# Projection stage: first projection ahead of both halves of the heads' products, first convolution ahead of both additions

### Which function is being tuned?

```python
proj = einsum('bld,pd->blp', hidden_states, in_proj_w)
gate, hbc, dt = proj[..., :I], proj[..., I:I + CONV_DIM], proj[..., -H:]
for k in range(K):                       # K = 4, causal
    conv = conv + pad[:, k:k + L, :] * conv_weight[:, k]
xBC = silu(conv)                         # x, B, C
# scan over L = 64: state = state * dA_t + dtx_t * B_t; y_t = state . C_t
y = ys + x * D
yn = y * rsqrt(mean(y * y over a group) + EPS) * norm_weight * silu(gate)
out = einsum('bli,di->bld', yn, out_proj_w)
```

### What was edited?

In each turn TensorE does the first projection before the first half of the heads' products, so that both halves stand behind it side by side. VectorE does the convolution of the first tile before both additions instead of between them. The end of the stage, behind the last turn, is as before.

```diff
         def c_pe_turn(pe, g, j, par):
             it = g * TILES + j * 2 + par
-            heads_out(pe, it, 0)
             pe.wait_ge(c_xt[par].sem, c_xt[par].at(g * 4 + j, 16))
             pe.wait_ge(c_wbc.sem, c_wbc.at(g, 16))
             project(pe, it, par, 0)
+            heads_out(pe, it, 0)
             heads_out(pe, it, 1)
             pe.wait_ge(c_wgate.sem, c_wgate.at(g, 16))
             project(pe, it, par, 1)
...
+            conv(0)
             y_add(dve, it, 0)
-            conv(0)
             y_add(dve, it, 1)
             y_gate(dve, it, 1 - par)
             scan(0)
```

### Where does the old version spend its time?

The page is one execution under the profiler, slowest core; times in us unless marked ns, Lnnn a source line. Parts: engine busy times, 40 slices in busy tenths (PEclk is TensorE's granted clock), DMA queues, the critical chain, the costliest instruction groups (busy, mean ns, idle before and its releaser), DMA issues. The chain is left out here.

```text
span 3416.0 us, 80018 instructions
## 1 busy us (share of the span) xinstructions
PE 3214.4 (94%) x27964; PEld 1747.9 (51%) x27964; DVE 2745.0 (80%) x4063; ACT 1931.4 (57%) x2938; POOL 926.1 (27%) x685
## 2 busy tenths in 40 slices
PE   7867878999999999999999999999999999999975
PEld 5655654555555555555555555555555555555543
DVE  8976997888888888888888888888888888888876
ACT  7877876555555555555555555555555555555545
POOL 7776841111111111111111111111111111211124
PEclk9988998999999999999999999999999999999988
DMA  2222125322332233224223422242223223322212
GB/s 79 60 62 74 32 93 157 95 84 83 112 94 81 81 116 90 81 81 124 81 81 81 124 81 81 81 124 81 81 82 124 81 81 87 118 81 81 69 34 86
DMA packets 141141, 299.48 MB, mean 88 GB/s; under 512 B 15009, under 2 KB 60705, under 8 KB 131873
## 3 DMA queue, kind: packets, MB, share of 16 engines
q1 hardware_dynamic: 138912, 290.44, 28.9%
q0 software_dynamic: 2176, 8.39, 0.7%
HBM read 247.93 MB, written 50.86 MB: 87 GB/s over the span
## 5 line engine op out<-in xcount | busy, mean ns | idle before, releaser
L786 PE MATMUL bank<-work 128*128 128x512 f16 x7680 | 1713.5, 380 | 0.0
L786 PEld LDWEIGHTS bank<-work 128*128 128x128 f16 x7680 | 736.6, 99 | 860.7 <-issue 2.7
L1043 DVE SCALAR_TENSOR_TENSOR work<-bank,cw,work 128x488 f32<-128x488 f32 (+2 forms) x1152 | 840.7, 730 | 207.4 <-ACT work L926 136.8
L826 PE MATMUL bank<-work 128*128 128x512 f16 x3120 | 707.9, 380 | 0.0
L931 ACT ACTIVATE work<-work 128x512 f32<-128x512 f32 x384 | 241.6, 629 | 736.3 <-DVE work L1043 735.7
L272 POOL TENSOR_TENSOR work<-work 128x896 f16<-128x896 f32 x72 | 165.2, 2294 | 1756.9 <-ACT work L267 1756.9
L926 ACT ACTIVATE work<-bank,cb,cw 128x512 f32<-128x512 f32 x384 | 297.2, 774 | 551.5 <-PE bank L786 551.5
L826 PEld LDWEIGHTS bank<-work 128*128 128x128 f16 x3120 | 305.9, 98 | 326.4 <-issue 3.6
L1056 DVE TENSOR_TENSOR_SCAN work<-work,eye 128x512 f32<-128x512 f32 x256 | 409.9, 1622 | 0.0
L1026 DVE SCALAR_TENSOR_TENSOR acc<-bank,work,acc 128x512 f32 x260 | 194.2, 747 | 221.0 <-PE bank L826 221.0
L405 POOL TENSOR_TENSOR work<-work,small 128x1024 f32<-128x1024 f32 x128 | 242.3, 1897 | 49.7 <-DVE small L394 49.6
(11 more groups left out here) (147 smaller groups left out, 3376.2 us busy)
## 6 DMA issues: line engine op xcount, KB each, us to landing
work<-in_w_all SPq DMA_DIRECT2D x154, 448.0 KB, 4.3
work<-xt SPq DMA_DIRECT2D x64, 1024.0 KB, 4.8
work<-da SPq DMA_DIRECT2D x128, 512.0 KB, 7.0
w_split<-work SPq DMA_DIRECT2D x72, 320.0 KB, 7.1
work<-w_split SPq DMA_DIRECT2D x24, 512.0 KB, 4.2
wo_split<-work SPq DMA_DIRECT2D x72, 128.0 KB, 7.5
acc<-in_x SPq DMA_DIRECT2D x32, 256.0 KB, 3.4
work<-w_split SPq DMA_DIRECT2D x8, 1024.0 KB, 5.8
```

The source lines that it names most:

```text
L786: mm = pe.matmul(b[:, :], w_g[:, w_part, n, k, :], xT[:, par, x_part, k, :], start=s == 0, stop=s == len(steps) - 1)
L826: mm = pe.matmul(bank[6 + q % 2][:, :], yn[:, y_part, t, q * P:(q + 1) * P], w_o[:, w_part, t, :], start=s == 0, stop=s == len(steps) - 1)
L1043: dve.scalar_tensor_tensor(out=o[:, :, s:], in0=h[:, :, 0:SEQ - s], scalar=cw[:, bass.ds(i, 1), tap], in1=o[:, :, s:], op0=ALU.mult, op1=A ...
```

### What were the times without the change?

| what | value |
|---|---|
| time, median of 3 runs | 3418.48 us (3416.52 to 3418.85) |
| profiled execution: its own time, span | 3417.97 us, 3416.0 us |
| busy over the span: TensorE, VectorE, ScalarE, GpSimd | 94%, 80%, 57%, 27% |
| stretch 1684 to 2026 us: TensorE, VectorE busy | 341.19, 276.98 of 342.00 us |
| convolution (L1043): idle before it, put down to the tap (L926) | 136.8 us in 64 waits |
| transposes (L850): waits put down to SiLU (L931), matmuls and weight loads together | 20.4 us in 64 waits |

### What did the forecast say?

TensorE was taken to bound every turn of the projection stage, with VectorE also binding even turns. Odd turns gain 0.17 us, even lose 0.08: 0.09 per pair, times 32, 3 us, giving 3415 us; range 3404 to 3425.

### Did it help?

Change in run time: -0.16%.

The changed kernel took 3412.01 us (median of 20 runs, 3409.91 to 3414.47) against 3417.31 us for the kernel before (20 runs, 3413.15 to 3420.95): 5.3 us less, a ratio of 0.9984 with a 95% interval of 0.9977 to 0.9991. The profiled execution took 3412.68 us, with a span of 3411.0 us. Nearly all of it lies in the projection stage: from the first `total_square` matmul (L810) to the last the profiled executions took 2703.2 us after and 2707.9 us before, 4.7 us of the 5.0 us between their spans.

The account below looks back on a forecast made before the run.

Parts of the forecast that it names:

- The split into even turns that gain nothing and odd turns that gain: Projection stage: even turns come out 0.08 us later, odd turns gain about 0.17 us.
- Its sum, 3 us: Projection stage: 0.17 - 0.08 = 0.09 us gained per pair of turns, times 32.
- the forecast 0.17 us: Gain of each odd turn, where TensorE alone was taken to bound the turn.
- The switch: TensorE's alternation between large and small products, one fewer per turn: path 0.15 to 0.20 us shorter.
- the way into the small products: TensorE's switch from large to small products: 0.10 us, from 2.69 against 2.59 us for twelve large matmuls.
- the way back: TensorE's switch from small to large products, estimated at 0.05 to 0.10 us.
- a longer wait at the transposes of the first x tile: Even turns: the 0.20 us wait for the SiLU grows, transposes come 1.28 - 1.20 = 0.08 us later.
- The predicted path: Even turns: VectorE's chain from first projection to first x tile's transposes takes on the first additions, 1.28 us.
- the 0.43 us of slack at the SiLU: Odd turns: SiLU ends 0.43 us before the transposes' weights load; slack shrinks by about 0.25 and holds.
- The feared way to the slower side: Odd turns' slack fails and VectorE's chain binds: each turn loses 0.15 to 0.2 us, about 3428 us.

### Why was the prediction right, and where its terms were not?

**The main cause.** Putting both halves of the heads' products side by side behind the first projection saves TensorE 0.27 us in each of the 64 turns (7.57 to 7.30 us from the out-product to the second projection). With the waits for the other engines out of the way this is worth 17.2 us: with the first convolution of even turns and GpSimd's addition of squares cut short in both kernels, the changed one took 3378.63 us and the other 3395.85. In the real kernel 5.3 us are left (3417.31 to 3412.01), because VectorE's chain, from the first convolution over the additions and the gating to the scans, got as much longer as it started earlier. Even turns are held by it and give all of the saving back (42.76 to 42.75 us); odd turns keep about half (42.04 to 41.90 us), since GpSimd, which follows VectorE's scans, holds up the norm's sums. Per pair of turns that is 0.15 us, and 32 pairs make 4.8 us.

**Forecast and time.** The prediction said 3415 us, within 0.2% of before, in a range of 3404 to 3425 us. The time was 3412.01 us, 0.16% less than the kernel before. The split into even turns that gain nothing and odd turns that gain was right. Its sum, 3 us against 5.3, came out of errors that partly cancelled, and that odd turns gained nearly the forecast 0.17 us (0.14) was luck: TensorE saved 0.27, and a wait that was not foreseen took 0.10 of it.

**The switch was mis-sized.** The prediction took 0.10 us for the way into the small products and estimated 0.05 to 0.10 us for the way back. They measured 0.09 and 0.17 us; the way back is the dearer one. The trace also shows what changes at a switch. The weight loads of the changed kernel's even turn (start, duration):

```profile
1994.40 2.47 PEld L786 LDWEIGHTS bank<-work 128*128 128x128 f16 x12
1997.29 1.96 PEld L801 LDWEIGHTS bank<-work 64*64 64x64 f32 x128 [0.42 <-issue]
1999.32 0.76 PEld L786 LDWEIGHTS bank<-work 128*128 128x128 f16 x5
```

From out-product to projection the weights load 0.21 us ahead of the matmuls, which start at 1994.61. Into and out of the small products load and matmul start together (1997.29, 1999.32), after 0.42 us without a load on the way in: nothing is loaded ahead across the switch. The Trainium skill says in "TensorEngine Tiling (Array Packing)", section Key Properties, that changing the tiling mode, not just the tile, drains TensorE. The trace agrees, with 0.27 us for one switch there and back between 128x128 and 64x64 tiles; the type changes at the same places, from float16 to float32, so these runs do not tell the two apart.

**Even turns: the right chain, and a second wait on it.** The prediction had the turn 0.08 us longer, since the additions, 1.28 us, move onto VectorE's chain and the projection comes only 1.20 us earlier; it saw the loss as a longer wait at the transposes of the first x tile. Four additions in a row took 2.47 us, so the two that moved cost 1.20, not 1.28 us, and the turn came out at -0.01 us. The wait at the transposes did not grow (0.20 us); a new one of 0.24 us arose ahead of the C times B products, which TensorE reaches first, over a path that the prediction had not followed: additions, VectorE's gating, then ScalarE's square and VectorE's second convolution, and the SiLU behind both. The predicted path grew as foreseen: from the first projection to the transposes it went from 20.59 to 21.77 us, 1.18 us more against a projection 1.19 us earlier, which by itself takes the saving back. So the mechanism was right, and part of the wait stood elsewhere. With VectorE's order changed alone the wait ahead of the C times B products grew to 1.17 us, and the kernel took 3488.19 us against 3418.65.

**Odd turns: the slack held, another one did not.** The prediction expected the 0.43 us of slack at the SiLU to shrink by 0.25 and hold; it shrank to 0.17 and held. It expected a gain of 0.17 us and the turn gained 0.14, although TensorE saved 0.27: the norm's sums now wait for GpSimd's sum of squares, 0.1 us. That sum ends 7.5 us after VectorE's two scans begin, before and after the change, and the scans begin 0.26 us later against TensorE; GpSimd had 0.16 us to spare. So this loss too is VectorE's chain, over an engine that the prediction left out. With GpSimd's sum of squares cut from 512 to 128 columns, and the first convolution of even turns cut as well, the odd turn went to 41.79 us, and that of the kernel before, with the same cuts, stayed at 42.05.

**The two halves of the change need each other.** TensorE's order alone made 3423.5 us of 3418.65, for then VectorE waited, ahead of the convolution, for products that now came later. VectorE's order alone added 69.5 us. Only together do they gain.

**The feared way to the slower side**, odd turns bound by VectorE's chain as well and some 3428 us, did not come: the chain took 0.10 us there, by way of GpSimd, and the slack at the SiLU held. With TensorE's order alone the odd turn was indeed slower than before (42.19 against 42.04 us).

### What carries over to other kernels?

When an engine that looks full gets faster, list what arrives in each turn with less slack than the saving, on every engine, and follow each path to its start; here three waits (of the C times B products, of the first transposes and of the norm sums) stood within a quarter of a microsecond of TensorE, and all three led back to VectorE's chain, one by way of GpSimd. To learn what a saving is worth, cut short the suspected chain in both kernels and compare them: 5.3 us became 17.2 us, which says where to work next. A cut shows only what lies behind it, so it must be made ahead of the point where the waiting paths part.

### What was not expected of the hardware?

Leaving the small float32 products costs more (0.17 us) than entering them (0.09 us). GpSimd's operations did not keep their length: in the odd turn its difference (L272) took 2.07 us before and 2.32 us after, its first addition of squares (L1104) 3.08 and 3.28 us, with the same sizes, while the two VectorE scans beside them took 3.98 and 3.99 us. What stays fixed is the end. Wherever the two scans took 3.98 us, in all eight kernels here, the difference ended 2.89 to 2.92 us after they began, whether it started 0.27 or 0.98 us behind them. In the changed kernel with the first scan of even turns cut from 512 to 64 columns it started, in nearly all of these turns, 1.21 us behind them; there the two scans took 2.33 us, and it ended 4.01 us after they began, 1.68 us after they ended. By these rows the two engines take turns there, and where the scans take 3.98 us, 3.98 - 2.33 = 1.65 us of them is waiting for GpSimd, which the profile counts as busy time of VectorE and which lies on its chain. The Trainium skill says in "SBUF — State Buffer", section Who interferes with whom, that of the engines only VectorE and GpSimd share a pair of ports, as an exclusive lock. The trace agrees, by the 2.89 to 2.92, the 4.01 and the 1.65 us above; but GpSimd's spans are rough in a profile, and the two were not run apart.
